# Attention and experts on one core: probabilities in the query banks, choice by max and max_index, low parts and output bias on GpSimd

## What was changed

- The scores are laid out window place, token, head, and the exponentials are written in place in the query banks (PSUM) where the tile sc was before. Row sums, the multiplication by the inverse sum (now VectorE's for every group) and the product with values read the banks.
- So the query copies of the next group (q_in) wait for the products with values of this group, and ScalarE does them later, among the hidden rows.
- The statistics of group t+4 are issued one at a time between the softmax steps of group t.
- choose uses max (sorted values of eight) and max_index (their places), one instruction of each for every token slot, a subtraction and two comparisons, where it had 12 steps that each waited for the one before. From group 2 on the places are written in the first query bank.
- From group 4 on ScalarE also copies the turned x to SBUF, and GpSimd subtracts the high part there.
- The output bias was a TensorE matmul per half group (ones by bias). Now GpSimd issues, for each group, a DMA that adds a 512 KB spread of the bias from DRAM to X once the group was normalised.

Runs of four or more removed lines are left out (they stand in the kernel above).

```diff
+            sp.dma_start(bias_dram, bass.AP(bo.tensor, 0, [[0, GROUP], [1, DIM]])).then_inc(s_bias, 16)
...
+            def add_bias(n):
+                pool.wait_ge(s_xn, n + 1)
+                if n == 0:
+                    for h in range(2):
+                        pool.wait_ge(s_x0[h], 16)
+                else:
+                    pool.wait_ge(s_x, 16 * n)
+                if n == 0:
+                    pool.wait_ge(s_bias, 16)
+                nc.gpsimd.dma_start(X[:, n * GROUP:(n + 1) * GROUP, :].rearrange("p j n -> p (j n)"),
+                                    bass.AP(bias_dram.tensor, 0, [[0, P], [1, GROUP * DIM]]), accum_op=ALU.add)\
+                    .then_inc(s_biased[n], 16)
             def result(t, h):
+                if h == 0:
+                    pool.wait_ge(s_biased[t], 16)
...
                 pool.wait_ge(s_gexp, n + 1)
+                op(g_first[:], g_exp[:], minus_one, ALU.subtract)
+                op(g_first[:], g_first[:], minus_one, ALU.pow)
+                op(g_second[:], g_exp[:], g_first[:], ALU.mult)
                 pool.wait_ge(s_top, TOP_STEPS * (n + 1))
...
+                for sel, weight in ((g_sel1, g_first), (g_sel2, g_second)):
+                    op(by_token(sel[:]), by_token(sel[:]), spread(weight[:, 0:1], [1, GROUP], [0, EXPERTS]), ALU.mult)
                 if past(n, 1):
                     pool.wait_ge(s_gT, n)
-                nc.gpsimd.tensor_tensor(spread(gates[:, 0:1], [1, GROUP], [GROUP, EXPERTS]), weight,
-                                        spread(g_sum[:, 0:1], [1, GROUP], [0, EXPERTS]), ALU.mult)\
-                    .then_inc(s_gate, 1)
+                nc.gpsimd.tensor_tensor(spread(gates[:, 0:1], [1, GROUP], [GROUP, EXPERTS]), by_token(g_sel1[:]),
+                                        by_token(g_sel2[:]), ALU.add).then_inc(s_gate, 1)
                 assert step[0] == GATE_STEPS
...
+            def low_part(n, b):
+                for h in range(2):
+                    pool.wait_ge(s_xcopy, 2 * (n - BY_POOL) + h + 1)
+                    rows = slice(h * HALF, (h + 1) * HALF)
+                    nc.gpsimd.tensor_tensor(x_lo[b][:, rows, :], xT_sb[:, rows, :], x_hi[b][:, rows, :].bitcast(f32),
+                                            ALU.subtract).then_inc(s_xlo, 1)
             def body(t):
                 pool.wait_ge(s_top, TOP_STEPS * min(t + 2, GROUPS))
                 if t == 1:
                     weigh(t + 1)
                 gated(t, 0)
+                if t + 2 >= BY_POOL and active(t + 2):
+                    low_part(t + 2, t % 2)
                 if t > 1 and active(t + 1):
                     weigh(t + 1)
                 gated(t, 1)
                 for h in range(2):
                     result(t - 1, h)
-                for h in range(2):
-                    probabilities(t, h)
+                if active(t + 2):
+                    add_bias(t + 2)
                 if active(t + 4):
                     scale_group(t + 4)
...
+                    if n >= BY_POOL:
+                        if n > BY_POOL:
+                            act.wait_ge(s_xlo, 2 * n - 1 + h)
+                        act.activation(xT_sb[:, rows, :], turned(n)[h][:], ACT.Copy).then_inc(s_xcopy, 1)
...
-                    act.wait_ge(s_exp, 2 * (t - 1) + h + 1)
+                    act.wait_ge(s_pv, 2 * (t - 1) + h + 1)
+                    if h == 0:
+                        act.wait_ge(s_top, TOP_STEPS * min(t + 2, GROUPS))
                 act.activation(qbank[h][:].rearrange("p (j n) -> p j n", n=DIM),
                                KV[:, bass.ds(t * GROUP + h * HALF, HALF), :], ACT.Copy).then_inc(s_q, 1)
             def exponentials(t, h):
                 act.wait_ge(s_dif, 2 * t + h + 1)
...
+                s = qbank[h][:, 0:HALF * WH]
+                act.activation(s, s, ACT.Exp, scale=SCALE).then_inc(s_exp, 1)
...
                 exponentials(t, 1)
                 if active(t + 2):
                     group_in(t + 2, (6, 7))
-                if active(t + 1):
-                    for h in range(2):
-                        q_in(t + 1, h)
                 if active(t + 3):
                     normalise(t + 3)
                 if active(t + 1):
-                    hidden(t + 1, range(0, 6))
+                    hidden(t + 1, range(0, 3))
+                    q_in(t + 1, 0)
+                    hidden(t + 1, range(3, 6))
                 attention_in(t, 0)
                 if active(t + 1):
                     hidden(t + 1, (6, 7))
+                    q_in(t + 1, 1)
...
+            def one_statistic(n, j):
+                if not active(n):
+                    return
+                if j == 0:
+                    dve.wait_ge(s_x, 16 * n)
+                    if n > EARLY:
+                        dve.wait_ge(s_norm, n - EARLY)
+                ins = nc.vector.bn_stats(group_rows[0][:, j, :], X[:, n * GROUP + j, :])
+                if j == GROUP - 1:
+                    ins.then_inc(s_stat, 1)
...
             def choose(n):
...
                 def by_token(a):
                     return spread(a, [EXPERTS, GROUP], [1, EXPERTS])
                 dve.wait_ge(s_qkv_sb, projected(n, GROUP - 1))
+                for j in range(GROUP):
+                    last = nc.vector.max(g_sorted[:, j, :], logit[n % 2][:, j, :])
+                last.then_inc(s_sorted, 1)
                 if past(n, 1):
                     dve.wait_ge(s_gexp, n)
-                done(nc.vector.tensor_reduce(g_top[:, 0, :], logit[n % 2][:], AX, ALU.max))
-                done(nc.vector.tensor_tensor(by_token(g_dif[:]), logit[n % 2][:], each(0), ALU.subtract))
+                dve.wait_ge(s_sorted, n + 1)
+                g_place = g_place_psum if n >= 2 else g_place_sb
+                for j in range(GROUP):
+                    last = nc.vector.max_index(g_place[:, j, :], g_sorted[:, j, :], logit[n % 2][:, j, :])
+                last.then_inc(s_top, 1)
+                nc.vector.tensor_tensor(g_dif[:], g_sorted[:, :, 1], g_sorted[:, :, 0], ALU.subtract).then_inc(s_top, 1)
                 if past(n, 1):
                     dve.wait_ge(s_gate, n)
...
+                dve.wait_ge(s_top, TOP_STEPS * n + 1)
+                for k, sel in enumerate((g_sel1, g_sel2)):
+                    nc.vector.tensor_tensor(by_token(sel[:]), by_token(expert),
+                                            spread(g_place[:, 0, k:k + 1], [EXPERTS, GROUP], [0, EXPERTS]),
+                                            ALU.is_equal).then_inc(s_top, 1)
...
-                    spread(prod[h][:, 0, 0:1], [DIM, WINDOW], [WINDOW * DIM, HALF], [1, DIM]),
-                    spread(qbank[h][:, 0:1], [0, WINDOW], [DIM, HALF], [1, DIM]),
-                    spread(windows(K0, slot), [DIM, WINDOW], [DIM, HALF], [1, DIM]),
+                    prod[h][:], spread(qbank[h][:, 0:1], [0, WINDOW], [1, HD]), windows(K0, slot),
                     ALU.mult).then_inc(s_qk, 1)
...
             def less_maximum(t, h):
                 dve.wait_ge(s_max, 2 * t + h + 1)
...
+                s = qbank[h][:, 0:HALF * WH].rearrange("p (k n) -> p k n", n=HW)
+                nc.vector.tensor_tensor(s, s, spread(smax[h][:, 0:1], [0, WINDOW], [1, HW]), ALU.subtract)\
+                    .then_inc(s_dif, 1)
             def total(t, h):
                 dve.wait_ge(s_exp, 2 * t + h + 1)
-                nc.vector.tensor_reduce(ssum[h][:], sc[h][:], AX, ALU.add).then_inc(s_sum, 1)
+                nc.vector.tensor_reduce(ssum[h][:], spread(qbank[h][:, 0:1], [1, HW], [HW, WINDOW]), AX, ALU.add)\
+                    .then_inc(s_sum, 1)
...
-                        spread(sc[h][:, first * HEADS, 0:1],
-                               [1, WINDOW], [WINDOW, pairs], [0, HEAD_DIM]),
+                        spread(qbank[h][:, first * HEADS:first * HEADS + 1],
+                               [HW, WINDOW], [1, pairs], [0, HEAD_DIM]),
                         spread(windows(V0, t * GROUP + h * HALF + first),
...
             def softmax(t):
+                n = t + 4 if t > 0 else GROUPS
                 scores_left(t)
+                one_statistic(n, 0)
                 for h in range(2):
                     maximum(t, h)
+                    one_statistic(n, 2 * h + 1)
                     less_maximum(t, h)
...
+                    one_statistic(n, 2 * h + 2)
+                total(t, 0)
+                one_statistic(n, 5)
+                inverse(t, 0)
+                one_statistic(n, 6)
+                total(t, 1)
+                probabilities(t, 0)
+                inverse(t, 1)
+                one_statistic(n, 7)
+                probabilities(t, 1)
+            def probabilities(t, h):
+                dve.wait_ge(s_rec, 2 * t + h + 1)
+                s = qbank[h][:, 0:HALF * WH].rearrange("p (k n) -> p k n", n=HW)
+                nc.vector.tensor_tensor(s, s, spread(srec[h][:, 0:1], [0, WINDOW], [1, HW]), ALU.mult)\
+                    .then_inc(s_prob, 1)
             def body(t, odd):
```

(107 more changed lines are left out.)

1 line of the change is left out of this document (removed).

## The computation

```python
def attention(hidden_states, w_q, b_q, w_k, b_k, w_v, b_v, w_o, b_o):
    q = hidden_states @ w_q + b_q
    k = hidden_states @ w_k + b_k
    v = hidden_states @ w_v + b_v
    ...
    offsets = (jnp.arange(KERNEL) - KERNEL // 2) * DILATION      # KERNEL 7
    idx = jnp.arange(s)[:, None] + offsets[None, :]
    valid = (idx >= 0) & (idx < s)
    ...
    scores = jnp.einsum('bhsd,bhskd->bhsk', q, k_win) * SCALE
    scores = jnp.where(valid[None, None], scores, -jnp.inf)
    attn = jax.nn.softmax(scores, axis=-1)
    out = jnp.einsum('bhsk,bhskd->bhsd', attn, v_win)
    ...
    return out @ w_o + b_o

def experts(x, Wg, bg, W1, W2):
    logits = xf @ Wg.T + bg
    top_gates, top_idx = jax.lax.top_k(logits, K)                # K 2 of E 8
    top_gates = jax.nn.softmax(top_gates, axis=-1)
    h = jax.nn.gelu(jnp.einsum('nd,erd->enr', xf, W1), approximate=False)
    eout = SCALING * jnp.einsum('enr,edr->ned', h, W2)
    ...
    out = jnp.sum(top_gates[:, :, None] * sel, axis=1)

xn = _layernorm(x, axis=-1)
x = x + attention(xn, ...) + experts(xn, ...)
```

## Baseline

| what | before |
|---|---|
| median of three runs | 280.11 us (279.38 to 281.16) |
| profiled execution, its own time | 279.07 us |
| its span in the trace | 277.3 us |
| TensorE matmuls busy | 254.1 us (92%) |
| VectorE busy | 258.8 us (93%) |
| ScalarE busy | 173.9 us (63%) |
| GpSimd busy | 192.9 us (70%) |
| granted TensorE clock, mean | 0.994 |
| chain of work that ended last: VectorE, TensorE, ScalarE, GpSimd | 48%, 25%, 11%, 6% |
| probabilities on GpSimd (L452) | 14 of 1794 ns mean; VectorE waited 0.9 us in all for them |
| first two groups of probabilities on VectorE (L966) | 2 of 588 ns mean |
| gates from DRAM to spread_gates | 32 transfers, 9.2 us to landing; GpSimd waited 10.3 us in all for them |

### One profiled run, no edit

How to read it: one execution, slowest core, us unless ns; L and a number is a source line. 1 busy time by engine, 2 the same in 40 slices (tenths; PEclk the granted TensorE clock), 3 DMA queues, 4 the chain that set the end, 5 groups by cost and what they waited for, 6 DMA issues and landing times.

```text
span 277.3 us, 5000 instructions
## 1 busy us (share of the span) xinstructions
PE 254.1 (92%) x1826; PEld 232.9 (84%) x1826; DVE 258.8 (93%) x379; ACT 173.9 (63%) x441; POOL 192.9 (70%) x188
## 2 busy tenths in 40 slices
PE   3987978798999899999999999999999999999685
PEld 3575867688999789978998899978998999889585
DVE  4979989999999999999999999999999999899992
ACT  1499986794469676796479565976576544643200
POOL 2634219947897999759985999739956798759500
PEclk9999999999999999999999999999999999999979
DMA  7655384002902850276005900393027600590102
GB/s 229 196 152 152 97 202 88 0 0 76 224 14 83 199 106 0 80 177 128 0 26 158 204 2 0 110 199 78 1 83 177 126 2 32 154 197 5 76 0 76
DMA packets 13398, 27.12 MB, mean 98 GB/s; under 512 B 1079, under 2 KB 2750, under 8 KB 13374
## 3 DMA queue, kind: packets, MB, share of 16 engines
q1 hardware_dynamic: 12940, 26.15, 37.3%
q10 hardware_dynamic: 434, 0.65, 0.7%
HBM read 22.34 MB, written 4.46 MB: 97 GB/s over the span
## 4 chain that ended last, share of the span: by engine, by line
DVE 48%; PE 25%; ACT 11%; issue 7%; POOL 6%; DMA 1%; DVEq 0%; POOLq 0%
DVE prod L870 11%; DVE prod L935 10%; PE chain L1187 9%; DVE qbank L879 8%; PE front L1155 5%; PE ybank L1131 4%; POOL hid L463 3%; ACT xn L523 2%; ACT sc L606 2%; ACT KV L568 2%; PE chain L1155 2%; DVE qbank L915 2%; DVE smax L909 2%; DVE x_lo L805 1%; POOL g_sum L428 1%
## 5 line engine op out<-in xcount | busy, mean ns | idle before, releaser
L463 POOL TENSOR_TENSOR hid<-hid,spread_gates 128x512 f32<-128x512 f32 x64 | 84.3, 1351 | 14.4 <-DMA spread_gates<-gates_dram 10.3
L935 DVE TENSOR_TENSOR prod<-sc,KV 128x3584 f32<-128x3584 f32 (+1 forms) x22 | 63.7, 2919 | 0.9 <-POOL sc L452 0.9
L870 DVE TENSOR_TENSOR prod<-qbank,KV 128x3584 f32<-128x3584 f32 x16 | 62.1, 3886 | 1.1 <-PE chain L1187 1.0
L1131 PEld LDWEIGHTS ybank<-w_sb,hid 128*128 128x128 f32 x512 | 59.7, 192 | 0.7
L1131 PE MATMUL ybank<-w_sb,hid 128*128 128x128 f32 x512 | 59.7, 275 | 0.0
L1187 PE MATMUL chain<-const_sb,prod 128*128 128x128 f32 x448 | 53.4, 278 | 4.4 <-DVE prod L935 3.6
L1187 PEld LDWEIGHTS chain<-const_sb,prod 128*128 128x128 f32 x448 | 51.0, 144 | 6.7 <-DVE prod L935 4.0
L614 ACT ACTIVATE oT_sb<-chain 128x512 f32<-128x512 f32 x16 | 9.6, 599 | 39.2 <-PE chain L1187 39.2
L452 POOL TENSOR_TENSOR sc<-sc,srec 128x448 f32<-128x448 f32 x14 | 25.1, 1794 | 11.6 <-DVE srec L927 11.6
L879 DVE TENSOR_REDUCE qbank<-prod 128x448 f32<-128x3584 f32 x8 | 31.1, 3894 | 0.2
L584 ACT ACTIVATE hid<-front 128x512 f32<-128x512 f32 x48 | 27.7, 597 | 4.9 <-PE front L1155 2.2
(11 more groups left out here) (151 smaller groups left out, 508.9 us busy)
## 6 DMA issues: line engine op xcount, KB each, us to landing
spread_gates<-gates_dram SPq DMA_DIRECT2D x32, 512.0 KB, 9.2
X<-in_x_dram SPq DMA_DIRECT2D x7, 512.0 KB, 3.5
out_dram<-X SPq DMA_DIRECT2D x7, 512.0 KB, 2.8
X<-in_x_dram SPq DMA_DIRECT2D x2, 256.0 KB, 3.9
out_dram<-X SPq DMA_DIRECT2D x2, 256.0 KB, 2.0
prod<-in_x_dram SPq DMA_DIRECT2D x2, 168.0 KB, 4.8
prod<-in_w_dram ACTq DMA_DIRECT2D x1, 256.0 KB, 5.5
w_sb<-in_w_dram SPq DMA_DIRECT2D x1, 256.0 KB, 4.4
```

Of the source, the lines that this page charges most:

```text
L463: nc.gpsimd.tensor_tensor(hid[:, i, :], hid[:, i, :], spread_gates[:, m, h * HD:(h + 1) * HD], ALU.mult).then_inc(s_hidg, 1)
L870: nc.vector.tensor_tensor(spread(prod[h][:, 0, 0:1], [DIM, WINDOW], [WINDOW * DIM, HALF], [1, DIM]), spread(qbank[h][:, 0:1], [0, WINDOW], ...
L935: last = nc.vector.tensor_tensor(spread(prod[h][:, 0, first * DIM:first * DIM + 1], [HD, WINDOW], [HEAD_DIM, pairs], [1, HEAD_DIM]), sprea ...
L1131: last = nc.tensor.matmul(ybank[h][:, j * DIM:(j + 1) * DIM], hid[:, h * CHUNKS + m, j * P:(j + 1) * P], w2_sb[:, m, :], start=False, stop ...
```

## Timing with the edit

The kernel now needs 5.6% more time.

The changed kernel takes 295.97 us (median of 4 runs, 294.19 to 299.5) against 279.96 us before (median of 4): a ratio of 1.056, 95% interval 1.050 to 1.062. It is about 16 us slower, although VectorE's busy time fell. (The ratio leaves out the execution of 299.5 us, a slow one at 1.8% above the fastest.)

The account below looks back on a forecast made before the run. The prediction took TensorE and VectorE, both full, to bound the kernel. Each list gets some 4 us shorter, about half a microsecond a group, so some 4 us come off 280.1: 276.0 us, range 269 to 283.

Parts of the forecast that it names:

- the 4 us that each list gets shorter: Steady stretches: VectorE some 4 us shorter, TensorE about 4, both full; about half a microsecond a group off the path.
- the bias on TensorE costs 4 us: TensorE loses sixteen bias matmuls, with the next matmul starting 0.23 us after one: about 4 us less.
- GpSimd's low parts are paid by the probabilities it loses: GpSimd, before the next group's gates: two low parts of some 1.3 us each, against 3.6 us of probabilities lost.
- The condition: The 3.6 us of probabilities GpSimd loses pay for its low parts only where it doesn't wait for the gates' transfers.
- The 3.6 us set against them: Probability work that GpSimd loses, 3.6 us, counted against the two low parts of some 1.3 us each that it gains.
- the strongest way to the other side: Choice about a microsecond a group longer, later gates stopping TensorE 1 us in four groups, added transfers: about 287 us; slower 0.18.
- the rival: The slower case: dear max and max_index, late gates, added transfers behind the gates' own; about 287 us; slower 0.18.
- The costly choice of experts: Slower case, in VectorE's choice: max and max_index cost over 0.2 us each, so it grows about a microsecond a group.
- the softmax and the query copies: VectorE gains 14 inverse-sum multiplications at 588 ns, 8.2 us; ScalarE's query copies wait for VectorE, among the hidden rows.
- a named risk: ScalarE's query copies now wait for VectorE, among the hidden rows that TensorE needs; no size was given.

## Afterwards

### Why the prediction was wrong

**The forecast was 276 us, range 269 to 283; measured were 296.** The main cause is a dependency loop that the forecast didn't count: gates to DRAM, spread back, GpSimd's products, weights and results, the store, the next gates. By rows of the kernel before it took 27.4 us a group, and 29.3 in a turn with slower products, 1 to 3 us below the 30.4 that TensorE and VectorE needed. The change lengthened it to 32.3, by GpSimd's low parts (2.5 us) and by adding transfers issued in the same microsecond as the gates (5.2 instead of 2.5 us to DRAM). Four turns of the loop account for 11.5 of the 16 us, and the late spread of the second group's gates, with three adding transfers beside it, for the other 4.4. With both undone and all the rest of the change kept the kernel took 275.4 us; with only the low parts back on VectorE 288.4; with only the bias back on TensorE 280.5. With nothing undone, but SyncE sending the gates ahead of the store, it took 282.6.

**Step: TensorE and VectorE are both full, so the time follows their lists, and it falls by the 4 us that each list gets shorter.** This is the step that failed. It was true of the kernel before, and says what a shorter list can bring at best, not that nothing else is near. VectorE's busy time fell from 258.8 to 252.7 us, as forecast in direction, and the time rose 16 us. A loop of waits has a length of its own, whatever the share of each member; GpSimd was at 70% and DMA at 37%.

**Step: the bias on TensorE costs 4 us, and its removal is a gain.** The price of the other side was left out of the sum. The eight adding transfers of 512 KB, in their place, cost 15.5 us more than the matmuls (296.0 against 280.5), and 13.0 where the low parts were back on VectorE (288.4 against 275.4). The first three were issued together beside a spread of gates in four transfers, the slowest of which landed in 18.5 us instead of 12. With the same transfers moved to where no gates were on their way to DRAM the kernel took 283.6 us: about 12 of the 15.5 us were the place.

**Step: GpSimd's low parts are paid by the probabilities it loses, where it doesn't wait for gates.** The condition was put rightly and its answer missed: the trace before showed GpSimd waiting up to 4.9 us for gates, five times and 10.3 us in all, and the forecast set nothing against it. It was the sign that the loop was nearly closed. Work taken from GpSimd ahead of such a wait makes the wait longer; work added behind it delays everything. The low parts alone cost 5.1 us (280.5 against 275.4). The 3.6 us set against them were too much as well: they are twice the mean of 1.79 us, but that mean is raised by three multiplications of 4.5 us, and 10 of the 14 took 0.97, so that GpSimd lost only 1.9 us of them in three of the turns.

**Step: the strongest way to the other side is a dear max and max_index, late gates and transfers behind the gates' own, about 287 us.** Half of it came true. TensorE did stand for the gates, up to 3.2 us in a group, and the transfers did collide. The time of the rival was too low because it gave the gates 1 us in four groups and the transfers nearly nothing. The costly choice of experts did not come: 2.31 us a group, where 2.2 was estimated and 2.96 was before.

**Step: the softmax and the query copies.** VectorE's multiplications by the inverse sum took 0.62 us each, where 0.588 was taken. ScalarE's later query copies, a named risk, did no harm that shows: with low parts and bias undone, the kernel was 4.8 us faster than before. Which of the choice, the interleaved statistics and the probabilities on VectorE that gain comes from was not tried apart.

**The clock** was 0.975 on the mean, where it was 0.994 before. From 84 to 88 us TensorE was busy for 0.16 us, as GpSimd's products waited for the late spread of the second group's gates, and from 88 to 94 the granted clock was 0.52, near the lower level of 1.2 GHz, with TensorE busy all the time. In the whole kernel TensorE's matmuls of the experts' second layer took 62.4 us in all where they took 59.7. This is some of the 16 us; it came after the waits and was not tried apart.

### What to carry to other kernels

Before moving work to an engine with idle time, follow one value that goes round: write down the loop from a buffer's release to its next release, with every transfer and the order in which each queue issues, and compare its length with the time a turn takes. If it is within a few microseconds, an engine at 55% is as critical as one at 93%. And place a large transfer by what is under way in that moment: it costs little by its bytes, and much when a small transfer that a loop waits for lies beside it; where the order of issue can take the small one out of the loop, that is cheaper than any work saved.

### What the runs showed of the hardware

- A 32 KB write to DRAM took 1.8 us with next to nothing beside it (the gates issued at 60.41), 2.5 beside a 512 KB store, and 5.2 beside that store and a 512 KB transfer that adds to SBUF. The Trainium skill ("DMA: Bandwidth & Descriptors", Queues, rings and completion order) says that each DMA engine goes round the queue rows that it has work for, a packet at a time. The 5.2 us fit that; no run here shows the order of the packets.
- An adding transfer of 512 KB landed in 5.2 us (median) in the place where no gates were on their way, 6.1 beside the store and gates, 14.3 when three were issued beside a spread. Issuing one took GpSimd 0.85 us, and 0.92 in the other place. For their bytes they held the DMA engines somewhat longer: 4.19 MB took 7.7% of the engines' span, 26.15 MB of plain transfers 35.6%, so 1.8% against 1.4% a MB.
- MAX8 on 128x8 followed one another at 0.08 us (eight in 0.63), and a max_index is two instructions, MATCH_VALUE_LOAD and FIND_INDEX8, 0.14 us a pair (127.87 to 128.01), although each shows 0.07 and 0.17.
